# A Fourier token mixer on eight cores: one f32 copy per fill for the transform over w, mode products in twelve short runs, a bank of its own for the inverse's last fill, and a later place for the last transposes

## What was changed

The result of the transform over y is kept in f32 (`spec_y`), so each of its four fills is copied once, fills 0 and 2 by ScalarE and 1 and 3 by VectorE, and the transform over w is one f32 matmul per kx with an f32 `fwd_w` in place of three f16 ones. The mode products of a group, before in six runs of 24 or 28 matmuls each (two of them back to back behind step 7), are cut into twelve runs of 12 or 16, placed at four points of each step from step 7 to step 2 of the next slot. The fills of the inverse over w use banks 2, 3, 2, 7 in place of 2, 3, 2, 3; the variance sums share bank 6 to make room; fill 3 is computed a step earlier and copied first in step 7, and the other copies move too. The transposes of the last quarter of a slot are issued in step 0 of the next slot, behind that step's scale load, in place of in step 7. ScalarE's GELU and its rounding are separate functions, with a copy of a fill between them in steps 2 and 3.

```diff
--- before.py
+++ after.py
     out = {k: v.astype(np.float32) for k, v in c.items()}
-    for name in ("fwd_y", "fwd_w", "inv_w", "inv_y"):
+    for name in ("fwd_y", "inv_w", "inv_y"):
...
     fwd_y = sb("fwd_y", [128, 2 * 2 * SK], F16)
-    fwd_w = sb("fwd_w", [128, 2 * 2 * RK], F16)
+    fwd_w = sb("fwd_w", [128, 2 * RK], F32)
...
     squares = sb("squares", [128, SQ * CHUNK], F32)
-    spec_y = sb("spec_y", [128, 2 * CH * 2 * SK], F16)
+    spec_y = sb("spec_y", [128, CH * 2 * SK], F32)
...
     for place, group in ((dev, (("fc0_w", XROWS, NCH * 128),)),
-                         (spec_y[:].bitcast(F32), (("conv_w", 128, LAYERS * 128), ("fc1_w", STACK, 128)))):
+                         (spec_y, (("conv_w", 128, LAYERS * 128), ("fc1_w", STACK, 128)))):
...
-    var_ps = [bank[6][:, 0:VARS], bank[7][:, 0:VARS]]
+    var_ps = bank[6][:, 0:VARS]
+    half_ps = (bank[2], bank[3], bank[2], bank[7])
...
              "var_read rstd_step rstd_ready rstd_stored cls_stored normed gelu_done "
-             "h_high h_ready rows_in fy_done fy_high fy_taken "
+             "h_high h_ready rows_in fy_done fy_act fy_dve "
...
-    def spec_y_view(part, f):
-        return spec_y[:].rearrange("p (h e c k) -> p h c e k", h=2, k=KX, c=CH)[:, part, 8 * f:8 * f + 8]
+    def spec_y_view(f):
+        return spec_y[:].rearrange("p (e c k) -> p c e k", k=KX, c=CH)[:, 8 * f:8 * f + 8]
...
+    def takes(g, t):
+        return (TAKE_INVERSE_AT if g <= FORWARD else LAST_TAKE_AT).get(t, ()) if has_inverse(g + 2) else ()
+    def first_takes(g, t):
+        return TAKE_INVERSE_FIRST_AT.get(t, ()) if g <= FORWARD and has_inverse(g + 2) else ()
...
-    TURN_AT = {4: 0, 5: 1, 6: 2, 7: 3}
-    MIX_AT = {(0, 0): ((1, 0),), (0, 1): ((1, 1),), (1, 0): ((2, 0),), (1, 1): ((2, 1),)}
-    FIRST_MIX_AT = NCH - 1
+    TURN_AT = {4: 0, 5: 1, 6: 2}
+    MIX_PARTS = (range(0, 4), range(4, 7), range(7, 10), range(10, KX))
+    MIX_AT = {(7, 1): ((0, 0),), (7, 3): ((0, 1),), (8, 0): ((0, 2),), (8, 1): ((0, 3),),
+              (8, 2): ((1, 0),), (8, 3): ((1, 1),), (9, 0): ((1, 2),), (9, 1): ((1, 3),),
+              (9, 2): ((2, 0),), (9, 3): ((2, 1),), (10, 0): ((2, 2),), (10, 1): ((2, 3),)}
     FORWARD_Y_AT = {(1, 1): 0, (2, 0): 1, (2, 1): 2, (3, 0): 3}
+    TAKE_Y_AT = {2: (0, 1), 3: (2, 3)}
...
     VARY_AT = {5: 0, 6: 1}
-    INVERSE_AT = {(5, 1): (0,), (6, 0): (1,), (6, 1): (2,), (7, 0): (3,)}
+    INVERSE_AT = {(5, 1): (0,), (6, 0): (1,), (6, 1): (2, 3)}
+    TAKE_INVERSE_AT, LAST_TAKE_AT = {5: (0,), 6: (1, 2)}, {6: (0, 1, 2, 3)}
+    TAKE_INVERSE_FIRST_AT = {7: (3,)}
...
                     load_scale(NCH * g + t + AHEAD)
+                if t == 0 and has_forward(g - 1):
+                    turn(g - 1, T_FILLS - 1)
...
                     pe.wait_ge(s["fc2_act"], FC2_BEFORE)
-            if f >= 2:
-                pe.wait_ge(s["inv_half"], D_FILLS * gd + f - 1)
+            if f == 2:
+                pe.wait_ge(s["inv_half"], D_FILLS * gd + 1)
...
             for j in range(2):
-                mm = product(inv_ps[f % 2][0:SK * QI, j * 256:(j + 1) * 256],
+                mm = product(half_ps[f][0:SK * QI, j * 256:(j + 1) * 256],
...
             half, n = divmod(t, HALF_NCH)
-            if n == 0 and g > 0:
-                pe.wait_ge(s["var_read"], 2 * g + half - 1)
+            if n == 0 and 2 * g + half > 0:
+                pe.wait_ge(s["var_read"], 2 * g + half)
...
                     c = (t % SQ) * CHUNK + j * 2 * VARS + x * VARS
-                    mm = nc.tensor.matmul(var_ps[half][CH * j:CH * (j + 1), :],
+                    mm = nc.tensor.matmul(var_ps[CH * j:CH * (j + 1), :],
...
             if f >= 2:
-                pe.wait_ge(s["fy_taken"], A_FILLS * g + f - 1)
+                pe.wait_ge(s[("fy_act", "fy_dve")[f % 2]], 2 * g + 1)
...
-            pe.wait_ge(s["fy_taken"], A_FILLS * (g + 1))
+            pe.wait_ge(s["fy_act"], 2 * (g + 1))
+            pe.wait_ge(s["fy_dve"], 2 * (g + 1))
...
                 pe.wait_ge(s["mix_low"], len(MIX_BANKS) * g)
-            yv = spec_y[:].rearrange("p (e m k) -> p e k m", e=2, k=KX)
+            yv = spec_y[:].rearrange("p (m k) -> p k m", k=KX)
...
                 for j, k in enumerate(ks):
-                    mm = product(inv_ps[f][:, j * 2 * RK:(j + 1) * 2 * RK],
-                                 lambda e: yv[:, e, k, :],
-                                 lambda e: fwd_w[:, e * 2 * RK:(e + 1) * 2 * RK])
+                    mm = nc.tensor.matmul(inv_ps[f][:, j * 2 * RK:(j + 1) * 2 * RK], yv[:, k, :], fwd_w[:],
+                                          start=True, stop=True)
...
-        def mix(g, n, half):
+        def mix(g, n, part):
             layer, f = g // nq, MIX_ORDER[n]
-            if (n, half) == (0, 0):
+            if (n, part) == (0, 0):
...
                     pe.wait_ge(s["inv_half"], D_FILLS * (g + 3 - nq + 1) - 1)
-            if (n, half) == (1, 0) and has_inverse(g + 3):
-                pe.wait_ge(s["inv_half"], D_FILLS * (g + 3 - nq + 1))
-            for k in (range(0, 7), range(7, KX))[half]:
+            for k in MIX_PARTS[part]:
...
                                           variants[:, m * NV * QI:(m + 1) * NV * QI], start=True, stop=True)
-            if half == 1:
+            if part == len(MIX_PARTS) - 1:
...
-            if has_forward(g - 2) and not has_last_modes(g - 2):
-                for n, half in MIX_AT.get((t, late), ()):
-                    mix(g - 2, n, half)
...
                 inverse_w(g + 2, f)
-            if (t, late) == (FIRST_MIX_AT, 1) and has_forward(g - 1) and not has_last_modes(g - 1):
-                for half in range(2):
-                    mix(g - 1, 0, half)
+        def mixes(g, t, place):
+            for of, at in ((g - 1, t), (g - 2, t + NCH)):
+                if has_forward(of) and not has_last_modes(of):
+                    for n, part in MIX_AT.get((at, place), ()):
+                        mix(of, n, part)
...
                     convolve(g + 1, t)
+                mixes(g, t, 0)
+                if following:
                     conv_modes(g + 1, t)
+                mixes(g, t, 1)
...
                     add_var(g, NCH - 1)
+                mixes(g, t, 2)
                 spectral(g, t, 0)
+                mixes(g, t, 3)
...
                 for n in range(MIX_FILLS):
-                    mix(g - 1, n, 0)
-                    mix(g - 1, n, 1)
+                    for part in range(len(MIX_PARTS)):
+                        mix(g - 1, n, part)
...
             act.wait_ge(s["inv_half_ps"], D_FILLS * (g - nq) + f + 1)
-            act.activation(half_view(g, 0, f), inv_ps[f % 2][0:SK * QI, :].rearrange(
+            act.activation(half_view(g, 0, f), half_ps[f][0:SK * QI, :].rearrange(
...
-        def gelu_high(g, t):
-            P, i = divmod(g, nq)
+        def gelu(g, t):
+            P = g // nq
...
+        def high_h(g, t):
             act.wait_ge(s["gelu_done"], 8 * g + t + 1)
-            act.activation(hidden[i][:, t * CHUNK:(t + 1) * CHUNK], chunk, ACT.Copy
+            act.activation(hidden[g % nq][:, t * CHUNK:(t + 1) * CHUNK], dev_chunk(g, t), ACT.Copy
...
-        def spec_y_high(g, f):
+        def take_y(g, f):
...
             act.wait_ge(s["fy_done"], A_FILLS * g + f + 1)
-            act.activation(spec_y_view(0, f), turn_ps[f % 2][:, 0:8 * 2 * SK].rearrange(
-                "p (c e k) -> p c e k", c=8, k=KX), ACT.Copy).then_inc(s["fy_high"], 1)
+            act.activation(spec_y_view(f), turn_ps[f % 2][:, 0:8 * 2 * SK].rearrange(
+                "p (c e k) -> p c e k", c=8, k=KX), ACT.Copy).then_inc(s["fy_act"], 1)
...
             for t in range(NCH):
+                for f in first_takes(g, t):
+                    half_high(g + 2, f)
                 if g >= 0:
-                    gelu_high(g, t)
+                    gelu(g, t)
+                if t in TAKE_Y_AT and has_forward(g - 1):
+                    take_y(g - 1, TAKE_Y_AT[t][0])
+                if g >= 0:
+                    high_h(g, t)
...
                     take_mix(g - 2, 0)
-                if has_forward(g - 1) and t == 2:
-                    spec_y_high(g - 1, 0)
-                if has_forward(g - 2) and not has_last_modes(g - 2) and t == 2:
...
                 if has_forward(g - 1):
-                    if t == 2:
-                        spec_y_high(g - 1, 1)
-                    if t == 3:
-                        spec_y_high(g - 1, 2)
-                        spec_y_high(g - 1, 3)
...
                         take_variants(g - 1, VARY_AT[t])
-                for late in range(2):
-                    for f in inverses(g, t, late):
-                        half_high(g + 2, f)
+                for f in takes(g, t):
+                    half_high(g + 2, f)
...
                     dve.wait_ge(s["rstd_ready"], n)
-                dve.tensor_scalar(var_eps[:], var_ps[half], EPS, None, ALU.add).then_inc(s["var_read"], 1)
```

(32 more changed lines are left out.)

## The computation

```python
B, H, W = (16, 64, 64)          # images of a core
WIDTH, LAYERS, M1, M2 = (32, 4, 12, 12)

def spectral_conv(x, w1, w2):
    b, c, h, w = x.shape
    x_ft = jnp.fft.rfft2(x)
    out_ft = jnp.zeros((b, w1.shape[1], h, w // 2 + 1), dtype=x_ft.dtype)
    out_ft = out_ft.at[:, :, :M1, :M2].set(jnp.einsum('bixy,ioxy->boxy', x_ft[:, :, :M1, :M2], w1))
    out_ft = out_ft.at[:, :, -M1:, :M2].set(jnp.einsum('bixy,ioxy->boxy', x_ft[:, :, -M1:, :M2], w2))
    return jnp.fft.irfft2(out_ft, s=(h, w))

h = layer_norm(x @ fc0_w + fc0_b, ln0_g, ln0_b)
h = jnp.transpose(h, (0, 3, 1, 2))
for i in range(LAYERS):
    w1 = w1r[i] + 1j * w1i[i]
    w2 = w2r[i] + 1j * w2i[i]
    x1 = spectral_conv(h, w1, w2)
    x2 = jnp.einsum('bchw,oc->bohw', h, conv_w[i]) + conv_b[i][None, :, None, None]
    h = x1 + x2
    h = jnp.transpose(h, (0, 2, 3, 1))
    h = layer_norm(h, ln_g[i], ln_b[i])
    if i < LAYERS - 1:
        h = gelu(h)
    h = jnp.transpose(h, (0, 3, 1, 2))
h = jnp.transpose(h, (0, 2, 3, 1))
h = gelu(h @ fc1_w + fc1_b)
h = gelu(h @ fc2_w + fc2_b)
h = h @ fc3_w + fc3_b
return h[..., 0]
# then, in the tail of the kernel, which the change leaves alone:
# a window attention, two mixtures of experts and a linear attention on 65 tokens of 64 an image
```

## Where the time went without the edit

| | |
|---|---|
| time, median of 3 runs | 1187.51 us (1186.97 to 1196.31) |
| the profiled execution's own time | 1185.07 us |
| its span on the slowest core | 1183.2 us (cores 1174.3 to 1183.2) |
| TensorE, matmuls | 917.2 us busy, 78% of the span |
| TensorE, weight loads | 592.3 us, 50% |
| VectorE | 575.4 us, 49% |
| ScalarE | 637.5 us, 54% |
| GpSimd | 496.0 us, 42% |
| DMA queue, share of 16 engines | 48.7% |

### Its profile

One profiled execution on the slowest core, in us unless ns is written; L12 is line 12 of the kernel. 1 busy time (PEld: TensorE's weight loads), 2 busy tenths in 40 slices (PEclk: granted clock), 3 DMA queues, 4 the chain that ended last, 5 costly groups with the idle time before them and its releaser, 6 DMA issues.

```text
span 1183.2 us, 31065 instructions; the slowest of 8 cores (1174.3 to 1183.2 us)
## 1 busy us (share of the span) xinstructions
PE 917.2 (78%) x12953; PEld 592.3 (50%) x12953; DVE 575.4 (49%) x1083; ACT 637.5 (54%) x1118; POOL 496.0 (42%) x737
## 2 busy tenths in 40 slices
PE   5347897887888788888898888888894692975837
PEld 2124565675667566766676663332121352444724
DVE  4345554654556465556654652233103467446357
ACT  2245665664666566556665668788982521532220
POOL 3984367643568543687343532233200610320010
PEclk9556688996989899989888988999986555555558
DMA  6368787668776778876667744544422000000000
GB/s 159 81 122 133 169 155 153 129 119 177 126 172 125 129 142 161 183 147 125 135 121 145 127 119 123 126 105 114 125 49 63 7 1 1 1 1 1 1 0 10
DMA packets 216320, 120.67 MB, mean 102 GB/s; under 512 B 183586, under 2 KB 184914, under 8 KB 216180
## 3 DMA queue, kind: packets, MB, share of 16 engines
q1 hardware_dynamic: 216180, 118.68, 48.7%
HBM read 61.60 MB, written 10.89 MB: 61 GB/s over the span
## 4 chain that ended last, share of the span: by engine, by line
PE 37%; DVE 17%; ACT 17%; issue 9%; POOL 7%; SPq 6%; DMA 6%; ACTq 0%; DVEq 0%; POOLq 0%
PE bank L203 15%; ACT dev L729 4%; SPq L371 4%; ACT rows L786 4%; DVE dev L880 3%; PE bank L619 2%; POOL hidden L1099 2%; DMA scale<-rstd_dram 2%; ACT squares L718 2%; PE bank L1314 2%; DVE half_inv L862 2%; PE bank L581 2%; PE bank L606 2%; PE bank L480 2%; ACT half_inv L710 1%
## 5 line engine op out<-in xcount | busy, mean ns | idle before, releaser
L1099 POOL TENSOR_TENSOR hidden<-dev,hidden 128x512 f16<-128x512 f32 x160 | 189.8, 1186 | 359.0 <-ACT hidden L733 359.0
L729 ACT ACTIVATE dev<-dev,shift,gain 128x512 f32<-128x512 f32 x160 | 130.5, 816 | 220.5 <-DVE dev L880 220.5
L872 DVE TENSOR_SCALAR dev<-bank,bias 128x512 f32<-128x512 f32 x160 | 119.6, 748 | 158.7 <-PE bank L203 158.1
L880 DVE TENSOR_TENSOR dev<-dev,scale 128x512 f32<-128x512 f32 x160 | 129.1, 808 | 125.1 <-DMA scale<-rstd_dram 124.4
L718 ACT ACTIVATE squares<-dev 128x512 f32<-128x512 f32 x160 | 99.4, 621 | 76.4 <-DVE dev L872 75.8
L203 PE MATMUL bank<-inv_y,half_inv 104*128 104x256 f16 x768 | 120.4, 299 | 23.2 <-DVE half_inv L862 23.2
L203 PE MATMUL bank<-fwd_y,rows 128*128 128x52 f16 x1536 | 108.1, 230 | 34.0 <-DVE spec_y L884 20.1
L203 PEld LDWEIGHTS bank<-inv_y,half_inv 104*128 104x128 f16 x768 | 98.7, 149 | 65.9 <-DVE half_inv L862 30.4
L203 PE MATMUL bank<-hidden,conv_w 128*128 128x512 f16 x384 | 120.3, 427 | 1.1 <-issue 1.1
L203 PEld LDWEIGHTS bank<-fwd_y,rows 128*128 128x128 f16 x1536 | 100.8, 167 | 40.8 <-DVE spec_y L884 21.8
L480 PE MATMUL bank<-squares,mean_sel 128*32 128x64 f32 x2560 | 79.3, 249 | 40.0 <-ACT squares L718 37.1
(11 more groups left out here) (264 smaller groups left out, 1545.8 us busy)
## 6 DMA issues: line engine op xcount, KB each, us to landing
scale<-rstd_dram SPq DMA_DIRECT2D x160, 256.0 KB, 3.9
mix_w<-in_mix_w SPq DMA_DIRECT2D x16, 624.0 KB, 6.2
mix_w<-hidden SPq DMA_DIRECT2D x132, 64.0 KB, 2.0
rstd_dram<-rstd SPq DMA_DIRECT2D x160, 32.0 KB
spec_dram<-stage SPq DMA_DIRECT2D x32, 156.0 KB, 3.6
mixed<-spec_dram SPq DMA_DIRECT2D x16, 312.0 KB, 3.3
variants<-hidden SPq DMA_DIRECT2D x60, 64.0 KB, 2.0
rows<-hidden SPq DMA_TRANSPOSE x128
```

Source lines behind the costliest of these rows:

```text
L729: act.activation(chunk, chunk, ACT.Gelu if 1 <= P < LAYERS else ACT.Identity, bias=shift[:, P:P + 1], scale=gain[:, P:P + 1]).then_inc(s[" ...
L872: dve.tensor_scalar(dev_chunk(g, t), conv_bank(g, t)[:], 1 / W_SCALE, bias[:, P:P + 1], ALU.mult, ALU.add).then_inc(s["dev_ready"], 1)
L880: dve.tensor_tensor(d, d, scale[n % SCALES][:], ALU.mult).then_inc(s["normed"], 1)
L1099: pool.tensor_tensor(state[:, QCOLS + t * CHUNK:QCOLS + (t + 1) * CHUNK], dev_chunk(g, t), state[:, t * CHUNK:(t + 1) * CHUNK], ALU.subtra ...
```

## On the chip

The edit cost 3.0% of the run time.

The changed kernel takes 1223.64 us (median of 4 runs, 1218.68 to 1224.63) against 1187.24 us for the kernel before on the same chips: a ratio of 1.0305, 95% interval 1.0267 to 1.0343. It is 3% slower; 1147 us and a gain had been forecast. Times are medians of all executions; the ratios leave out an execution in which one half of the chip's cores ran at a lower granted clock than the other.

The account below looks back on a forecast made before the run. TensorE was taken to bound the kernel at 40 us a group; sixteen groups at 3.0 us give 48 us, new waits take back 8, so 40 us off: 1147 us, between 1115 and 1178.

Parts of the forecast that it names:

- That step: Transform over w: 39 f16 products to 26 recorded f32 ones saves up to 0.8 us a group; 0.3 counted.
- The strong rival: Transform over w, kx-first test: f32 weights of 128 columns slow by themselves, run 6.5 us or more, 1215 to 1235 us.
- fewer waits might mean fewer stretches at the low clock: TensorE's clock: fewer waits may mean fewer low-clock stretches, given as why the range's low end goes further; no separate size.
- The waits named: TensorE, twelve groups: 21.4 us before modes' half, 10.5 before inverse, 15.6 before transform over y, 11.0 of issue gaps.
- new waits: For mode products ending in step 2 just ahead of their copies and the single variance bank: take back 8 us.
- That second step: TensorE's idle time: a little over half of 58.5 us in twelve groups is real gain, about 2.7 us a group.
- The twelve short runs of mode products: Mode products: short runs should partly cover 11.0 us of issue gaps inside the long runs, in twelve groups.
- The wait for the scale: VectorE's 43.7 us: issuing the third scale load before the last transposes should cut part; mostly off TensorE's path, nothing counted.
- The way to the other side: DMA 0.74 busy, later mode copies hold the scale's queue: 2 us a group added, about 1205 us; slower 0.06.

## Looking back

### Why the prediction was wrong

**The main cause: the f32 transform over w reads its weights with a stride, and each of its recorded products takes 265 ns in place of 65.** The transform was forecast to save 0.3 us a group: up to 0.8 for 26 recorded products in place of 39, had they kept the 65 ns of the f16 ones, and less since an f32 pass may be longer. That step failed. It took 6.9 us a group in place of 2.5: 4.4 us more in each of 16 groups, 70 us of TensorE work. With this part alone, f32 and single copies, put into the kernel before, the time was 1219.2 us against 1185.5; with it alone taken out of the changed kernel, 1180.0 us against 1223.6. And with `spec_y` laid out so that the 128 weight columns of a product lie side by side and not 13 elements apart, f32 and all else kept, it was 1177.4 us, and the run took 3.10 us. So 3.8 us of a group's 4.4 are the stride, and only 0.6 are f32 without it. The low clock does not make the run long: it took 6.89 us at a granted clock of 0.50 too, in the first two groups.

The strong rival, that f32 weights are slow whatever their layout, holds to a lesser degree: 119 ns a product side by side, 65 ns for a strided f16 one (f16 side by side was not run). The Trainium skill says in "TensorE: Matmul & The Clock Gate", section "Weight-path perf modes — Fast Weight Load (FWL) and DoubleRow", that fast weight load is on only for 128 weights of a type other than FP32. That agrees in direction with 65 ns against 119 ns. The section "LDWEIGHTS (loading the stationary operand)" of the same page gives P/1.2 ns for P columns, an estimate of 107 ns here. Side by side and at the full clock the products start 112 ns apart, close to it (119 ns is the run's 3.10 us over 26). At a granted clock of 0.50 they start 213 ns apart, and with the stride 257 ns; these do not fit, and the measurement decides.

**The clock goes the same way.** The prediction held that fewer waits might mean fewer stretches at the low clock. The waits were halved, and the mean granted clock of the 150 to 630 us stretch fell from 0.90 to 0.86. The strided f32 run, in which weight loads fill the time, is followed by a low stretch. In one group it was 1.00 before the run, 0.81 in it, and 0.56 in the 4.8 us behind it, where a convolution took 1.48 us and not 0.81; in all eleven groups of the stretch it was 1.00 before and 0.50 to 0.57 behind. With the weights side by side it stayed at 1.00 in the run and behind it in all twelve, and the mean of the stretch was 0.92.

**The waits named were real, and three of the four went as forecast, but the time did not follow.** The prediction counted 58.5 us of TensorE's idle time in twelve groups as removable and took a little over half as gain, 2.7 us a group, after which new waits were to take back 8 us in all. With the f32 transform undone, all the rest of the change gained 5.5 us (1180.0 against 1185.5), not 35. That second step failed as well: TensorE idled 74 us in twelve groups before, and 74 us in that kernel. In place of the waits for copies ahead of the modes' half, the inverse and the transform over y stand waits ahead of the mode products (43.3 us against 11.1, of it 18.6 us for copies of the inverse) and for the rows (15.7 us against 5.0). The largest of TensorE's waits was now for its own code: the gaps put down to "issue", for which the profile shows nothing waited for, grew from 18.5 to 31.8 us. Each of them lies at the same place of a block of 256 TensorE instructions and ends 1.2 to 1.8 us after a 16,384-byte transfer of the instruction queue landed. That rests on the places in the traces; no run changed the code's loading. The rows were tried: without a quarter of the transposes, in the kernel with weights side by side, the time fell from 1177.4 to 1162.4 us, though that takes away DMA traffic too.

**The twelve short runs of mode products** were expected to cover part of 11 us of issue gaps. This step failed too: the gaps stand where a block of code ends, and cutting the runs does not move that. Put back to six long runs in the kernel with weights side by side, the time went from a ratio of 0.9935 to 0.9894 to the kernel before: short runs cost about 5 us. In twelve groups they took 63.3 us of TensorE and the long ones 47.0, with the same 39 us of idle time ahead of them.

**The wait for the scale** was rightly left out of the sum. It went from 43.7 us to 0.3, and with the last transposes back in step 7 it was 41.3 us again at the same time, 1223.9 us. The way to the other side that the prediction named, the later mode copies holding up the queue that loads the scale (about 1205 us), is not what happened: that wait was gone, the DMA share of the stretch fell from 0.74 to 0.63, and the same late copies with the f16 transform gave 1180.0 us.

**Why 70 us of new work showed as 36.** A group took 41.8 us in place of 39.7. TensorE was busy 38.4 us of it and not 33.5, and idle 3.3 us and not 6.1: of 4.9 us more work a group, 2.8 were made up by less idle time. The f32 part cost 34 us in the kernel before and 44 us in the changed one; no run tells what makes the 10 us between them.

What stays open: why f32 loads with a step of 52 bytes take more than twice as long as side by side, while f16 products with steps of 26 and 64 bytes take 65 and 71 ns; and why the code comes late, and how much time loading it earlier would give. No run here was made for either.

### What to carry to other kernels

A product saved is not time saved where weight loads set the pace: with 48 columns behind 128 weights, look at the spacing of the products, and price a new dtype together with the layout of its weights. Lay f32 weights out side by side, even if the copies that write them get slower (0.59 to 1.00 us each here, off TensorE). When waits of an in-order engine are removed one by one, add up its idle time a group before and after: if that sum stays, the next wait has taken over. If idle time put down to "issue" comes in lumps of 1 to 3 us, look for transfers of the instruction queue that landed just ahead, and count instructions before reordering them.

### What was not expected of the hardware

- An f32 transform with 128 weight columns 13 elements apart: 265 ns a recorded product, at a granted clock of 0.81 in the run as at 0.50. Side by side: 119 ns at 1.00, 223 ns at 0.50. The f16 products with columns 13 elements apart: 65 ns; the f16 transform over y with columns 32 elements apart: 24 products in 1.70 us, 71 ns.
- The granted clock fell in and behind a run that TensorE was never idle in: 1.00, 0.81, 0.56 within 15 us, and likewise around all eleven such runs.
- Idle time of TensorE put down to "issue" is a wait for code: 131 gaps in eight kernels, all at the same place of a block of 256 instructions, all ending 1.2 to 1.8 us after a 16,384-byte transfer of the instruction queue landed; 18.5 us in twelve groups of the kernel before, 39 us in thirteen of the one without the last transposes.
- A PSUM copy of 416 f32 elements a partition into a layout with a step of 128 elements took 997 ns on VectorE and 870 on ScalarE; into rows of 13 side by side, 592 and 528 ns.
